# Graph layers: two score and gate tiles, the score row's wait moved behind the reduction, a degree one-hot moved to ScalarE

## The diff under test

In `attend_phase`, `score` and `gate` get two tiles each, taken in turn by a fourth argument `odd` of every engine's `body` (the unchanged bodies of the other engines take it too; those hunks are left out here). At k == 0 VectorE's wait for the copied score row, and the flooring of it, stand behind the gate sum and the reduction to scores instead of ahead of them. In `degrees_phase`, of the four one-hots of the turn's last group, GpSimd makes three and ScalarE the first, in two steps (distance, then Relu) as for its own group; ScalarE's distance wait and its wait for free buffers cover that tile too.

```diff
@@ -532,8 +532,8 @@
         idx = sb("idx", [P, RING, GT], I32)
         win = sb("win", [P, RING, GT, width])
         spread = sb("spread", [P, 2, GT, P])
-        score = sb("score", [P, TURN, H])
-        gate = sb("gate", [P, TURN, H]) if gated else None
+        score = sb("score", [P, 2, TURN, H])
+        gate = sb("gate", [P, 2, TURN, H]) if gated else None
         max_flags, sum_flags = sb("max_flags", [R, FLAGW]), sb("sum_flags", [R, FLAGW])
         max_tiles, sum_tiles = sb("max_tiles", [H, 3, TURN]), sb("sum_tiles", [H, 3, TURN])
         floored = sb("floored", [R, P]) if floor is not None else None
@@ -587,12 +587,12 @@
             step = 2 * LAPS
             first, last = LAPS, LAPS + (TURNS - LAPS) // step * step
             for T in range(-1, first):
-                body(T, T % LAPS, T // LAPS)
+                body(T, T % LAPS, T // LAPS, T % 2)
             with engine.Fori(0, (last - first) // step) as it:
                 for j in range(step):
-                    body(it * step + first + j, j % LAPS, it * 2 + 1 + j // LAPS)
+                    body(it * step + first + j, j % LAPS, it * 2 + 1 + j // LAPS, (first + j) % 2)
             for T in range(last, TURNS + 3):
-                body(T, T % LAPS, T // LAPS)
+                body(T, T % LAPS, T // LAPS, T % 2)
 
         def is_group(n):
             return not isinstance(n, int) or 0 <= n < NG
@@ -695,8 +695,8 @@
                         if not (isinstance(c, int) and c == 0):
                             pe.wait_ge(weights_copied, c)
                         if gated:
-                            nc.tensor.transpose(gate_rows, gate[:, :, :].rearrange("p t h -> p (t h)"), env.ident[:, :])
-                        nc.tensor.transpose(score_rows, score[:, :, :].rearrange("p t h -> p (t h)"), env.ident[:, :]
+                            nc.tensor.transpose(gate_rows, gate[:, 1 - odd, :, :].rearrange("p t h -> p (t h)"), env.ident[:, :])
+                        nc.tensor.transpose(score_rows, score[:, 1 - odd, :, :].rearrange("p t h -> p (t h)"), env.ident[:, :]
                                             ).then_inc(rows_turned, 1)
                     if is_group(a):
                         pe.wait_ge(scaled, a + 1)
@@ -845,10 +845,6 @@
                         scale_rows(a, third, k)
                     if k == 0 and (is_chunk(T - 2) or is_group(b)):
                         starts += window_starts(nc, mybir.EngineType.DVE, env, T - 2, 1, GT)
-                    if here and k == 0:
-                        dve.wait_ge(rows_copied, c + 1)
-                        if floor is not None:
-                            linked(V.tensor_scalar(floored[:, :], score_row[:, :], floor, None, ALU.max))
                     if here and k == 1:
                         dve.wait_ge(runs_spread, c * 2 + 1)
                         for side in range(2):
@@ -868,11 +864,15 @@
                         linked(ins)
                     if is_group(g):
                         if gated:
-                            V.tensor_tensor(gate[:, k * GT:(k + 1) * GT, :], rows[:, slot(third, k), :, F:width],
+                            V.tensor_tensor(gate[:, odd, k * GT:(k + 1) * GT, :], rows[:, slot(third, k), :, F:width],
                                             want[:, k % 2, :, F:width], ALU.add)
                         dve.wait_ge(multiplied, g + 1)
-                        V.tensor_reduce(score[:, k * GT:(k + 1) * GT, :], head_rows.rearrange(
+                        V.tensor_reduce(score[:, odd, k * GT:(k + 1) * GT, :], head_rows.rearrange(
                             "p u (h d) -> p u h d", h=H), AX.X, ALU.add).then_inc(scored, 1)
+                    if here and k == 0:
+                        dve.wait_ge(rows_copied, c + 1)
+                        if floor is not None:
+                            linked(V.tensor_scalar(floored[:, :], score_row[:, :], floor, None, ALU.max))
                     if here and k == 0:
                         dve.wait_ge(max_loaded, c * 32 + 32)
                         if floor is not None:
@@ -1103,8 +1103,10 @@
         mask = sb("mask", [P, 2, TURN, BLOCKS], BF16)
         parts = sb("parts", [P, 2, TURN, BLOCKS, NCOLS], BF16)
         onehot = sb("onehot", [P, 2, RING - 1, GT, P], BF16)
-        wide_onehot = sb("wide_onehot", [P, 2, GT, P])
+        extra_onehot = sb("extra_onehot", [P, 2, P], BF16)
+        wide_onehot = sb("wide_onehot", [P, 2, GT - 1, P])
         distance = sb("distance", [P, GT, P])
+        extra_distance = sb("extra_distance", [P, P])
         nodes = sb("nodes", [P, 2, NB + BLOCKS, NCOLS])
         degree = sb("degree", [P, NB, 2])
         sums = ctx.enter_context(nc.psum_tensor("sums" + tag, [P, DEG_BANKS, 512], F32))
@@ -1125,8 +1127,8 @@
             for turn in range(TURNS):
                 if turn >= 2:
                     pool.wait_ge(paired, 2 * turn - 2)
-                for u in range(GT):
-                    t = turn * TURN + 3 * GT + u
+                for u in range(GT - 1):
+                    t = turn * TURN + 3 * GT + 1 + u
                     ins = nc.gpsimd.tensor_scalar(wide_onehot[:, turn % 2, u, :], env.iota[:, :], low[:, t:t + 1], None,
                                                   ALU.is_equal)
                 ins.then_inc(built3, 1)
@@ -1141,10 +1143,14 @@
                     t = turn * TURN + GT + u
                     ins = nc.scalar.activation(distance[:, u, :], env.iota[:, :], ACT.Abs, bias=low[:, t:t + 1],
                                                scale=-1.0)
+                t = turn * TURN + 3 * GT
+                ins = nc.scalar.activation(extra_distance[:, :], env.iota[:, :], ACT.Abs, bias=low[:, t:t + 1],
+                                           scale=-1.0)
                 ins.then_inc(distances, 1)
                 act.wait_ge(distances, turn + 1)
                 if turn >= 2:
-                    act.wait_ge(paired, 2 * turn - 3)
+                    act.wait_ge(paired, 2 * turn - 2)
+                nc.scalar.activation(extra_onehot[:, turn % 2, :], extra_distance[:, :], ACT.Relu, bias=1.0, scale=-1.0)
                 nc.scalar.activation(onehot[:, turn % 2, 1, :, :], distance[:, :, :], ACT.Relu, bias=1.0, scale=-1.0
                                      ).then_inc(built1, 1)
             act.wait_ge(to_root, 1)
@@ -1165,7 +1171,8 @@
                             if k < RING - 1:
                                 places = onehot[:, turn % 2, k, u, :]
                             else:
-                                places = wide_onehot[:, turn % 2, u, :].bitcast(BF16)[:, 1::2]
+                                places = (extra_onehot[:, turn % 2, :] if u == 0 else
+                                          wide_onehot[:, turn % 2, u - 1, :].bitcast(BF16)[:, 1::2])
                             ins = nc.tensor.matmul(sums[:, j % DEG_BANKS, 0:BLOCKS * NCOLS], lhsT=places,
                                                    rhs=parts[:, turn % 2, k * GT + u, :, :].rearrange("p b c -> p (b c)"),
                                                    start=k % 2 == 0 and u == 0, stop=k % 2 == 1 and u == GT - 1)
```

More of the change, by code:

```diff
@@ L612, in load_flags, with body @@
                              ).then_inc(loaded, 16)
-            def body(T, third, lap):
+            def body(T, third, lap, odd):
                 if is_group(T * RING):
```

## The computation

```python
# degrees (they feed the norms and log_in)
deg = jax.ops.segment_sum(ew, dst, num_segments=n_nodes) + 1.0
dis = jnp.where(deg > 0, jax.lax.rsqrt(deg), 0.0)
...
# attention, one head: H = 1
scores = jnp.sum(q_dst * k_t, axis=-1) / scale
attn = _sparse_softmax(scores * mu[edge_type], dst, N)      # floor of the maximum: -1e9
out = jax.ops.segment_sum(V[src] * attn[:, None], dst, num_segments=N)
...
# diffusion, first hop: H = 8, gated
e = jnp.sum(fh[src] * ft[dst] * attn_p, axis=-1) / D * log_in[dst][:, None]
gate = jax.nn.sigmoid(gh[src] + gt[dst])
mx = jax.ops.segment_max(e, dst, num_segments=n)
tag = jnp.exp(e - mx[dst]) * gate
a = tag / jax.ops.segment_sum(tag, dst, num_segments=n)[dst]
agg = jax.ops.segment_sum(f[src] * a[..., None], dst, num_segments=n)
```

## The kernel as it stood

| | |
|---|---|
| median of 3 runs | 10658.97 us (10656.67 to 10662.16) |
| the profiled execution | 10680.17 us, its span 10678.3 us |
| busy: TensorE, VectorE, ScalarE, GpSimd | 49%, 54%, 18%, 68% |
| GpSimd one-hots of the degrees (L1130) | 208 instructions, 186.7 us |
| GpSimd gathers of the attention (L654, Ktab) | 832 instructions, 792.1 us |
| GpSimd gathers of the gated stage (L654, FTtab) | 832 instructions, 820.5 us |

### Profiler output for the unedited kernel

The page is one execution under the profiler, slowest core; times in us unless marked ns, Lnnn a source line. Parts: engine busy times, 40 slices in busy tenths (PEclk is TensorE's granted clock), DMA queues, the critical chain, the costliest instruction groups (busy, mean ns, idle before and its releaser), DMA issues. The chain is left out here.

```text
span 10678.3 us, 207377 instructions
## 1 busy us (share of the span) xinstructions
PE 5223.9 (49%) x24370; PEld 4411.2 (41%) x24370; DVE 5739.2 (54%) x17435; ACT 1930.9 (18%) x5120; POOL 7210.1 (68%) x7605
## 2 busy tenths in 40 slices
PE   1344434448777744443677744443444444444445
PEld 1333333334566633332566643333333333333333
DVE  6444554454677743334688864444444444444444
ACT  4000000003677720002566620000000000000002
POOL 7777677760677747772577747776777677767771
PEclk9999955558677755555777765555555555555556
DMA  1222212214666622111666632222222222122211
GB/s 38 57 56 56 57 54 56 56 57 180 185 177 177 177 57 56 56 56 45 163 176 177 176 97 56 56 56 59 56 56 56 59 56 56 56 59 56 56 56 37
DMA packets 819105, 889.11 MB, mean 83 GB/s; under 512 B 297386, under 2 KB 665304, under 8 KB 811450
## 3 DMA queue, kind: packets, MB, share of 16 engines
q0 software_dynamic: 259968, 590.81, 19.7%
q1 hardware_dynamic: 531324, 279.49, 9.3%
q10 hardware_dynamic: 26432, 6.82, 0.3%
HBM read 779.49 MB, written 117.36 MB: 84 GB/s over the span
## 5 line engine op out<-in xcount | busy, mean ns | idle before, releaser
L411 PE MATMUL sums<-onehot,rows 128*128 128x128 f32 x11256 | 2921.3, 440 | 4147.3 <-DVE rows L427 3237.3
L411 PEld LDWEIGHTS sums<-onehot,rows 128*128 128x128 f32 x11256 | 2510.5, 328 | 4558.7 <-DVE rows L427 2065.8
L387 POOL DMA_INDIRECT rows<-Ftab,idx x3216 | 3054.4, 950 | 1024.2 <-issue 951.4
L387 POOL DMA_INDIRECT rows<-Htab,idx x2412 | 2296.3, 952 | 832.4 <-issue 678.1
L506 DVE TENSOR_TENSOR acc<-acc,sums 128x128 f32 x5824 | 1669.6, 287 | 1178.9 <-PE sums L411 559.4
L427 DVE TENSOR_TENSOR rows<-rows,W 128x512 f32<-128x512 f32 x832 | 567.4, 682 | 1712.0 <-DMA rows<-Ftab,idx 1666.5
L654 POOL DMA_INDIRECT big<-Ktab,idx x832 | 792.1, 952 | 557.0 <-DMA idx<-kidx_groups 304.3
L654 POOL DMA_INDIRECT big<-FTtab,idx x832 | 820.5, 986 | 426.7 <-issue 229.7
L84 DVE TENSOR_TENSOR onehot<-iota_near,dloc 128x512 f32<-128x512 f32 x1456 | 994.2, 683 | 0.3
L427 DVE TENSOR_TENSOR rows<-rows,eweight 128x512 f32<-128x512 f32 (+1 forms) x416 | 283.3, 681 | 869.1 <-DMA rows<-Htab,idx 846.4
L690 PE MATMUL want<-win,spread 128*128 128x128 f32 (+1 forms) x3328 | 659.9, 358 | 146.7 <-ACT spread L780 111.6
(11 more groups left out here) (262 smaller groups left out, 5369.7 us busy)
## 6 DMA issues: line engine op xcount, KB each, us to landing
lone<-Ftab ACTq DMA_DIRECT2D x7552, 0.5 KB
lone<-Ftab SPq DMA_DIRECT2D x6784, 0.5 KB
lone<-Htab ACTq DMA_DIRECT2D x5664, 0.5 KB
lone<-Htab SPq DMA_DIRECT2D x5088, 0.5 KB
win<-Dtab SPq DMA_DIRECT2D x832, 68.0 KB
win<-Qtab SPq DMA_DIRECT2D x832, 64.0 KB
rows<-Ftab,idx POOLq DMA_INDIRECT x3216
Ktab<-kv SPq DMA_DIRECT2D x49, 1024.0 KB
```

What stands on the lines that cost most here:

```text
L387: nc.gpsimd.indirect_dma_start(rows[:, k, u, :], None, table, bass.IndirectOffsetOnAxis(ap=idx[:, n % 2, k, u:u + 1], axis=0)).then_inc(fe ...
L411: ins = nc.tensor.matmul(sums[:, k % BANKS, u, :], lhsT=lhsT, rhs=onehot[:, k, u, :], start=True, stop=True)
```

## A guess before measuring

The prediction took GpSimd to bound the kernel's changed stages, by one-hots in the degrees and gathers in the fused stages. 10659 - 36 (degrees) - 10 (fused stages) = 10613 us, 8 times in 10 between 10592 and 10640 us.

## Measured

The edit hardly moved the run time (-0.28%).

The changed kernel takes 10628.69 us (median of 9 runs, 10625.45 to 10632.08) against 10658.97 us (9 runs): 30.3 us less, a ratio of 0.9972 with a 95% interval of 0.9963 to 0.9981. The profiled execution after took 10632.08 us, its span is 10630.0 us.

A forecast was written before the change was run, and what follows sets the result against it.

The forecast's parts named there:

- GpSimd sets the pace of the degrees: Degrees: GpSimd's 208 one-hots run without a pause, 186.7 us or 3.6 us a turn, while the other engines wait.
- Three one-hots on GpSimd instead of four take 2.7 us; 0.7 us off each of 52 turns, 36 us: Degrees: three engines come out nearly level at 2.7 to 2.9 us a turn, 36 us less in all.
- ScalarE can take the extra tile within that turn: Degrees: ScalarE's 2.1 us a turn plus a distance and a Relu of about 0.3 us each, 2.7 us.
- VectorE doesn't bound the attention and the gated stage, GpSimd's gathers do, so the moved wait is worth 5 us in each, not 35: Fused stages: gathers nearly back to back, 19 us of slack in the attention; 5 us gained per stage, 10 in all.
- Earlier scores ask for the next indices earlier and recover some slack: Fused stages: earlier requests for idx and windows recover some of the 19 us of slack; 5 us taken per stage.
- The rival, that a denser VectorE stretches the gathers by 0.035 us each: 1664 gathers cost 58 us; ScalarE and GpSimd hindering one another leave 25 us in the degrees: about 10692 us; slower 0.03.

## Review

### Why the prediction was right in direction and its gain half as large again as the measured one

The main cause of the 30.3 us is the degree one-hot that moved from GpSimd to ScalarE. With that part alone the kernel took 10632.51 us against 10656.97 us, 24.5 us less, and in the traces of before and after the degrees' last product stands 26 us earlier. The forecast was 10613 us, within 10592 to 10640 us, a gain of 46 us; measured were 10628.69 us, a gain of 30.3 us.

- **GpSimd sets the pace of the degrees.** Right. Once it has started, its record has no gap before the change and one of 1.6 us after it, while TensorE waits for it, and with one compare a turn in place of three the turn fell from 2.97 to 2.39 us.
- **Three one-hots on GpSimd instead of four take 2.7 us; 0.7 us off each of 52 turns, 36 us.** Mis-sized; this is the term that carries most of the miss, 11.5 of 15.7 us. The forecast took GpSimd's turn times three quarters, as if a compare kept its length of some 0.9 us, and added 0.2 us, as the other engines came out nearly level. The turn fell from 3.46 to 2.97 us, 0.49 us, and the term measured 24.5 us. The mean compare grew to 1040 ns, since VectorE packs the same work into a shorter turn, busy for 94.1 of 110 us instead of 82.1. That this is a cause and not a coincidence was shown by taking one build of VectorE's turn away: the mean compare fell from 1020 to 904 ns and the turn from 2.97 to 2.62 us. Single compares agree: almost wholly in a pause of VectorE one takes 0.60 us, beside its builds 1.38 us.

  An estimate from these turns says what should have been counted. VectorE's work fell from 2.54 to 1.86 us a turn (94.10 x 2.97 / 110 and 78.14 x 2.62 / 110) and the turn by 0.35 us, so each microsecond of VectorE's work holds GpSimd up by about half a microsecond, some 1.3 us a turn in both kernels. That part stays when a compare goes. What goes is the compare's own length, (3.46 - 1.3) / 4 = 0.54 us or (2.97 - 1.3) / 3 = 0.56 us, and not its mean of 0.92 us.

  The Trainium skill, in "SBUF — State Buffer", section "SBUF: two separate sides", says that VectorE, in an instruction with two inputs in SBUF, and a GpSimd instruction that reads SBUF exclude one another on a shared pair of ports for the whole instruction. The trace agrees in direction (VectorE's builds have two such inputs). It doesn't show exclusion for the whole length, and here the measurement decides: VectorE's one-hots, mask and parts, whose two inputs both lie in SBUF, take about 2.3 us a turn; three compares at the shortest seen, 593 ns, would bring that to 4.1 us one after the other, and the turn is 2.97 us.
- **ScalarE can take the extra tile within that turn.** Right. It waits 30.5 us for TensorE instead of 78.3 us over the stage, and with one compare a turn, when it does the same work, the whole turn is 2.39 us.
- **VectorE doesn't bound the attention and the gated stage, GpSimd's gathers do, so the moved wait is worth 5 us in each, not 35.** That the rest of VectorE's gain turns into waiting was right: its waits come to 133 us before and 132 us after, of 500 us in the attention. The size of 10 us held by luck, as its reason didn't. Alone, that part took 10646.28 us, 10.7 us less, with a ratio of 0.9982 to 1.0 that reaches no change at all. The reason given was GpSimd's spacing of gathers at about 1.25 us. With one gather in four left out, which leaves GpSimd some 135 of 500 us of slack beside that spacing, the stages shortened by only 13 and 14 us, and the moved wait still was worth nothing in the attention (1045.2 against 1046.2 us). So a second limit lies within some 1.3% of GpSimd's pace. The timeline suggests a chain that leads from the copy of the score row through ScalarE's weighting and TensorE's sums and flips to the scan of `runs_max`: 4.31 us before, 4.30 us after. Part of VectorE's new free time ends in the wait there (28.2 us of waiting before, 35.9 us after, in 500 us), and part in a wait for its own multiplication (0.0 and 14.2 us).
- **Earlier scores ask for the next indices earlier and recover some slack.** Not seen. GpSimd's waits for its indices in the attention, without the first, were 15.4 us before and 17.5 us after.

The rival, that a denser VectorE stretches the gathers by 0.035 us each, didn't come about: their means were 952 and 986 ns before, 951 and 980 ns after. What it feared for the gathers happened to the compares of the degrees instead. The same rival had the degrees give back all but 25 us; 24.5 us were measured, but through VectorE, while it named ScalarE.

Open is where the 10.7 us of the fused part lie, if they are real. Beside the new degrees the same part brought 3.8 us (10632.51 and 10628.69 us, not taken side by side). The gated stage is 3.1 us shorter with it at the full number of gathers and 5.7 us at three, but traces of the same code differ by 6.9 us there; the attention is 1.0 us longer in both cases. Open too is what the second limit is. That TensorE's program order holds the ends' product back in that chain was read from the timeline and not tried by moving it, and with one gather in four left out GpSimd also waited for index transfers (76.1 us) and for free buffers (65.4 us) in those 500 us.

### What to carry to other kernels

When work moves away from the engine that sets the pace, the engines that waited for it grow denser. If they slow the pacing engine, its remaining instructions lengthen, and the gain is not count times mean: it is nearer to count times the length that one instruction has while the others are idle, which single records show. A wait that is taken off an engine is worth something only if the next thing which that engine waits for comes earlier too; follow the chain from the old wait's releaser to the next wait before counting a saving. An engine whose queue looks full need not be the only limit: take a quarter of its work out and see what the stage does. Before a difference of a few microseconds in a stage is read as an effect, look at how far traces of the same code differ there.

### What the runs showed of the hardware that was not expected

- A GpSimd compare of 128x128 f32 has no fixed length. In the changed kernel its shortest record in the degrees is 593 ns, its median 1133 ns and its longest 2247 ns; with one compare a turn and VectorE never idle the mean was 1428 ns. GpSimd's busy time counts that stretching as work, so 100% busy is not 100% its own need.
- The 52 compares that left GpSimd were worth little there: 208 took 186.7 us and 156 took 159.4 us, so the removed ones saved 27.3 us, 0.53 us each, less than the shortest compare on record (0.59 us).
